# Three pairs of matmul operands placed 64 bytes off a multiple of 128 in a three-layer graph network

## The chip, the cores and the metric

The kernel runs on one core of a Trainium2 chip. The metric is the device time of one execution in microseconds, the median of several runs. TensorE is the matrix engine (PE in the profile, and PEld for its weight loads), VectorE is DVE, ScalarE is ACT, GpSimd is POOL and SyncE is SP, which issues nearly all transfers.

## The reference, cut to what matters

Sixteen graphs of 512 nodes with 256 features each go through three layers with one adjacency per graph, then a residual and a normalization over the features. All is float32.

```python
# x (16, 512, 256), adj (16, 512, 512), W1..W3 (256, 256), b1..b3 (256,)
def _gcn_layer(x, adj, W, b):
    support = jnp.einsum('bnf,fh->bnh', x, W)
    return jnp.einsum('bnm,bmh->bnh', adj, support) + b
h = relu(_gcn_layer(x, adj, W1, b1))
h = relu(_gcn_layer(h, adj, W2, b2))
out = _gcn_layer(h, adj, W3, b3)
x = x + out
return (x - mean(x, axis=-1)) / sqrt(var(x, axis=-1) + 1e-5)
```

## The kernel before, in words

Every float32 operand of a matmul is split into a high part in fp32r and a low part, also fp32r, that holds the rest; a product is three matmuls (`three_passes`, L288 to L292): high times high, high (stationary) times low (moving), low times high. A matmul has a stationary operand of 128 x 128, which a weight load brings into the array, and a moving operand of 128 partitions by 256 or 512 columns. The profile names the moving operand first and the stationary one second, so `acc_c<-s_hi,adjT_hi` has s3_hi moving and adjT_hi stationary. Buffers are named without their number, so that s_hi may be s2_hi or s3_hi.

TensorE works off six blocks in each step of a loop over the graphs, written by hand for graph b and its successor (`step`, L417 to L423):

- `aggregate(b+1)`: 24 matmuls of 512 columns. x_hi and x_lo are stationary, the transposed adjacency (adjT_hi, adjT_lo) is moving.
- `hidden2(b)`: 24 of 512. The second support (s2_hi, s2_lo) is stationary, adjT moving.
- `dense1(b+1)`: 12 of 512. W1 (w_hi, w_lo) is stationary, axT moving.
- `support3(b)`: 24 of 256. The second layer's transposed output (h2T_hi, h2T_lo) is stationary, W3 moving.
- `support2(b+1)`: 24 of 256. The first layer's transposed output (h1T_hi, h1T_lo) is stationary, W2 moving.
- `output(b)`: 48 of 256. adjT is stationary, the third support (s3_hi, s3_lo) is moving.

Behind each block ScalarE copies the PSUM banks to the high part (L476, or L482 and L485 with bias and relu), and VectorE makes the low part from the difference (L571). TensorE waits for the low parts with semaphores: the supports wait for each half of h2T_lo or h1T_lo (L356), the half with k = 1 being wanted 6 matmuls into the block, and output for both halves of s3_lo (L391). VectorE also transposes the next adjacency in 32 x 32 squares and does the normalization; GpSimd makes x_lo, adds b3 to x and computes 1/sqrt.

SBUF tensors are allocated one behind the other in the order in which `sb` (L50) is called. The addresses within a partition, from the built program: every tensor from ident (16512) to y2 (183936) starts at a multiple of 128; b1_col, b2_col and the small tensors behind them take a multiple of 32 bytes each, and the former two 64 bytes together. Slices of an operand that a matmul reads are multiples of 512 bytes from its start.

| tensors | address before | modulo 128 | address after | modulo 128 |
|---|---|---|---|---|
| w_hi, w_lo | 24192, 30336 | 0 | the same | 0 |
| adjT_hi0 to adjT_lo2 | 65152 to 106112 | 0 | the same | 0 |
| x_hi, x_lo, axT_hi, axT_lo | 126592 to 138880 | 0 | the same | 0 |
| h1T_hi, h1T_lo | 142976, 147072 | 0 | 163520, 167616 | 64 |
| h2T_hi, h2T_lo | 151168, 155264 | 0 | 171712, 175808 | 64 |
| s2_hi, s2_lo | 159360, 163456 | 0 | 142976, 147072 | 0 |
| s3_hi, s3_lo | 167552, 171648 | 0 | 179904, 184000 | 64 |
| y0, y1, y2 | 175744 to 183936 | 0 | 151168 to 159360 | 0 |
| b1_col, b2_col | 188032, 188064 | 0, 32 | 163456, 163488 | 0, 32 |
| minus_half (first of the small tensors) | 188096 | 64 | the same | 64 |

Of the kernel before, what the change touches and what calls it, by code (L numbers as in the profile page):

```python
# [34 lines left out]
P = 128  # L35
SLOTS = 3
# [10 lines left out]
F32R = mybir.dt.float32r  # L47


def gcn_resnorm(nc, x, adj, W1, b1, W2, b2, W3, b3, out):  # L50
    B, N, F = x.shape
    MT = N // P
    FT = F // P
# [14 lines left out]
    with ExitStack() as ctx:  # L68
        def sb(name, shape, dt=F32):
            return ctx.enter_context(nc.sbuf_tensor(name, shape, dt))  # L70
# [19 lines left out]
        x_lo = sb("x_lo", [P, MT, F], F32R)  # L90
        axT_hi = sb("axT_hi", [P, FT, N], F32R)
        axT_lo = sb("axT_lo", [P, FT, N], F32R)
        h1T_hi = sb("h1T_hi", [P, FT, N], F32R)
        h1T_lo = sb("h1T_lo", [P, FT, N], F32R)
        h2T_hi = sb("h2T_hi", [P, FT, N], F32R)
        h2T_lo = sb("h2T_lo", [P, FT, N], F32R)
        s2_hi = sb("s2_hi", [P, MT, F], F32R)
        s2_lo = sb("s2_lo", [P, MT, F], F32R)
        s3_hi = sb("s3_hi", [P, MT, F], F32R)
        s3_lo = sb("s3_lo", [P, MT, F], F32R)  # L100
        y = [sb(f"y{s}", [P, MT, F]) for s in range(SLOTS)]
        b1_col = sb("b1_col", [P, FT])
        b2_col = sb("b2_col", [P, FT])
        minus_half = sb("minus_half", [P, PER_BANK])
        stats = sb("stats", [P, MT, 6])
        mean_sum = sb("mean_sum", [P, MT])
# [632 lines left out]
```

## Time and profile before

| | |
|---|---|
| median of 3 runs | 423.56 us (423.3 to 423.61) |
| profiled execution | 423.42 us, its span 421.6 us |
| busy share | PE 97%, PEld 88%, DVE 73%, ACT 41%, POOL 24% |
| TensorE clock granted | 0.995 of full over the span |
| data moved | 35.06 MB, 83 GB/s |

The span is the time from the first to the last instruction of the profiled execution; its time has about 1.8 us around it. A row of the profile gives the line in the code, the engine, the operation, output and inputs, the shapes, and busy time with the mean of one instruction. Matmuls are pipelined: their durations (0.28 us for 256 columns) overlap, and the time that one takes from the next is the distance of their starts.

### The profile page before, as it was taken

What the parts mean: (1) busy time and instruction counts of PE and PEld (TensorE: products, weight loads), DVE (VectorE), ACT (ScalarE), POOL (GpSimd) and SP (SyncE); (2) the same over time, 40 slices, a digit from 0 to 9 for tenths busy, and PEclk for the clock granted to TensorE, in tenths of its full rate; (3) what the DMA queues carried; (4) which work ended last, traced back from release to release, by engine and by line L of the source; (5) the groups of instructions that cost most, each with busy time, mean ns of one, the idle gap of its engine ahead of it and who ended that gap; (6) DMA issues with size and microseconds to landing.
All of it is one profiled execution on the core that took longest, in us unless ns stands there. A gap on an engine that the chain in (4) does not pass through costs nothing.

```text
span 421.6 us, 6953 instructions
## 1 busy us (share of the span) xinstructions
PE 410.4 (97%) x2533; PEld 368.9 (88%) x2533; DVE 308.6 (73%) x653; ACT 173.7 (41%) x292; POOL 102.6 (24%) x76
## 2 busy tenths in 40 slices
PE   7899999999999999999999999999999999999993
PEld 4789989898898989989898898989989898998993
DVE  3645877959688695977959687795977869685556
ACT  3626263352625516163352625426163451625230
POOL 3042212323023232212323122232302223121022
PEclk9999999999999999999999999999999999999997
DMA  7784063170714517053260804417062361101003
GB/s 231 214 160 71 1 143 58 52 147 25 155 19 117 82 50 149 9 141 50 76 123 25 171 3 123 76 50 149 25 143 33 101 101 42 57 2 50 2 2 100
DMA packets 135805, 35.06 MB, mean 83 GB/s; under 512 B 117104, under 2 KB 134768, under 8 KB 135792
## 3 DMA queue, kind: packets, MB, share of 16 engines
q1 hardware_dynamic: 135648, 34.74, 37.0%
q8 instruction: 9, 0.15, 0.1%
q10 hardware_dynamic: 144, 0.13, 0.1%
q14 instruction: 4, 0.03, 0.0%
HBM read 26.48 MB, written 8.39 MB: 83 GB/s over the span
## 4 chain that ended last, share of the span: by engine, by line
PE 92%; DVE 2%; DMA 2%; SPq 1%; issue 1%; POOL 1%; ACT 0%; DVEq 0%; POOLq 0%
PE acc_b L290 10%; PE acc_b L292 10%; PE acc_b L291 10%; PE acc_c L290 10%; PE acc_c L292 10%; PE acc_c L291 10%; PE acc_a L292 5%; PE acc_a L291 5%; PE acc_a L290 5%; PE acc_a L328 5%; PE acc_a L329 5%; PE acc_a L332 5%; DMA adj_raw<-in_adj 2%; DVE y L652 1%; POOL x_lo L240 1%
## 5 line engine op out<-in xcount | busy, mean ns | idle before, releaser
L240 POOL TENSOR_TENSOR x_lo<-x_rows,x_hi 128x1024 fp32r<-128x1024 f32 x15 | 36.2, 2413 | 160.9 <-DVE x_hi L598 150.4
L290 PE MATMUL acc_c<-s_hi,adjT_hi 128*128 128x256 f32 x248 | 70.2, 283 | 0.1
L291 PE MATMUL acc_c<-s_lo,adjT_hi 128*128 128x256 f32 x248 | 70.2, 283 | 0.0
L292 PE MATMUL acc_c<-s_hi,adjT_lo 128*128 128x256 f32 x248 | 70.2, 283 | 0.0
L476 ACT ACTIVATE axT_hi<-acc_a 128x512 fp32r<-128x512 f32 x32 | 19.2, 599 | 106.6 <-PE acc_a L292 105.4
L255 POOL TENSOR_TENSOR rstd<-var_eps,minus_half 128x2 f32<-128x2 f32 (+1 forms) x34 | 24.8, 730 | 148.2 <-DVE var_eps L626 143.9
L469 ACT ACTIVATE adjT_hi<-turned 128x512 fp32r<-128x512 f32 x62 | 36.6, 598 | 55.9 <-DVE turned L554 50.1
L652 DVE TENSOR_SCALAR y<-y,mean,rstd 128x256 f32<-128x256 f32 x60 | 50.8, 888 | 4.7 <-POOL rstd L255 4.7
L290 PE MATMUL acc_b<-adjT_hi,s_hi 128*128 128x512 f32 x128 | 49.8, 389 | 0.0
L291 PE MATMUL acc_b<-adjT_lo,s_hi 128*128 128x512 f32 x128 | 49.8, 389 | 0.0
L292 PE MATMUL acc_b<-adjT_hi,s_lo 128*128 128x512 f32 x128 | 49.8, 389 | 0.0
L290 PEld LDWEIGHTS acc_c<-s_hi,adjT_hi 128*128 128x128 f32 x248 | 47.6, 192 | 0.3 <-issue 0.3
L291 PEld LDWEIGHTS acc_c<-s_lo,adjT_hi 128*128 128x128 f32 x248 | 47.6, 192 | 0.0
L292 PEld LDWEIGHTS acc_c<-s_hi,adjT_lo 128*128 128x128 f32 x248 | 47.6, 192 | 0.0
L571 DVE TENSOR_TENSOR h2T_lo<-acc_b,h2T_hi 128x512 fp32r<-128x512 f32 x32 | 22.1, 691 | 28.5 <-ACT h2T_hi L485 28.5
L560 DVE TENSOR_TENSOR adjT_lo<-turned,adjT_hi 128x512 fp32r<-128x512 f32 x62 | 40.0, 685 | 2.8 <-ACT adjT_hi L469 0.8
L571 DVE TENSOR_TENSOR s_lo<-acc_b,s_hi 128x512 fp32r<-128x512 f32 x32 | 20.6, 686 | 25.4 <-ACT s_hi L476 25.4
L328 PE MATMUL acc_a<-adjT_hi,x_hi 128*128 128x512 f32 x96 | 37.7, 392 | 1.2 <-POOL x_lo L274 1.0
L247 POOL TENSOR_TENSOR x_rows<-x_rows,b_rows 128x1024 f32<-128x1024 f32 x16 | 38.2, 2389 | 0.0
L571 DVE TENSOR_TENSOR h1T_lo<-acc_c,h1T_hi 128x512 fp32r<-128x512 f32 x32 | 22.1, 691 | 21.4 <-ACT h1T_hi L485 21.4
L329 PE MATMUL acc_a<-adjT_hi,x_lo 128*128 128x512 f32 x96 | 37.6, 391 | 0.0
L290 PE MATMUL acc_b<-w_hi,h1T_hi 128*128 128x256 f32 x128 | 36.4, 285 | 0.4 <-DVE h1T_lo L571 0.4
(83 smaller groups left out, 968.8 us busy)
## 6 DMA issues: line engine op xcount, KB each, us to landing
adj_raw<-in_adj SPq DMA_DIRECT2D x60, 256.0 KB, 4.5
out_y<-y SPq DMA_DIRECT2D x31, 256.0 KB, 2.2
x_rows<-in_x SPq DMA_DIRECT2D x15, 512.0 KB, 3.6
adj_raw<-in_adj SPq DMA_DIRECT2D x1, 1024.0 KB, 7.7
w_raw<-in_W SPq DMA_DIRECT2D x3, 256.0 KB, 4.4
x_rows<-in_x SPq DMA_DIRECT2D x4, 128.0 KB, 4.1
b_rows<-in_b SPq DMA_DIRECT2D x1, 512.0 KB, 12.7
out_y<-y SPq DMA_DIRECT2D x1, 128.0 KB, 2.1
```

The costliest lines, as they stand in the source:

```text
L240: nc.gpsimd.tensor_tensor(x_lo[:], x_rows[s][:], x_hi[:].bitcast(F32), ALU.subtract).then_inc(x_lo_ready, 1)
L247: nc.gpsimd.tensor_tensor(x_rows[s][:], x_rows[s][:], b3_rows[:], ALU.add).then_inc(x_biased, 1)
L255: nc.gpsimd.tensor_tensor(rstd[:, mine], var_eps[:, mine], minus_half[:, :len(tiles)], ALU.pow).then_inc(rstd_ready, 1)
L290: nc.tensor.matmul(acc, st_hi, mv_hi, start=start, stop=False)
L291: nc.tensor.matmul(acc, st_hi, mv_lo, start=False, stop=False)
L292: return nc.tensor.matmul(acc, st_lo, mv_hi, start=False, stop=stop)
L328: nc.tensor.matmul(acc[:], hi, adjT_hi[s][:, k], start=k == 0, stop=False)
L329: nc.tensor.matmul(acc[:], lo, adjT_hi[s][:, k], start=False, stop=False)
L469: nc.scalar.activation(adjT_hi[u % SLOTS][:, k], source[:], ACT.Copy).then_inc(adjT_hi_ready, 1)
L560: nc.vector.tensor_tensor(adjT_lo[s][:, k], source[:], adjT_hi[s][:, k].bitcast(F32), ALU.subtract).then_inc(adjT_lo_ready, 1)
L571: nc.vector.tensor_tensor(lo[half], acc[half][:], hi[half].bitcast(F32), ALU.subtract).then_inc(lo_ready, 1)
L652: last = nc.vector.tensor_scalar(y[s][:, n], y[s][:, n], mean[:, n:n + 1], rstd[:, n:n + 1], ALU.subtract, ALU.mult)
```

## The change

The order of allocation changes, and nothing else. s2, y, b1_col and b2_col now come ahead of h1T, h2T and s3. As the two bias columns take 64 bytes together, the six tensors behind them (h1T, h2T and s3, high and low) start 64 bytes past a multiple of 128. The sequence of instructions is the same on all five engines.

```diff
--- before.py
+++ after.py
@@ -90,17 +90,17 @@
         x_lo = sb("x_lo", [P, MT, F], F32R)
         axT_hi = sb("axT_hi", [P, FT, N], F32R)
         axT_lo = sb("axT_lo", [P, FT, N], F32R)
+        s2_hi = sb("s2_hi", [P, MT, F], F32R)
+        s2_lo = sb("s2_lo", [P, MT, F], F32R)
+        y = [sb(f"y{s}", [P, MT, F]) for s in range(SLOTS)]
+        b1_col = sb("b1_col", [P, FT])
+        b2_col = sb("b2_col", [P, FT])
         h1T_hi = sb("h1T_hi", [P, FT, N], F32R)
         h1T_lo = sb("h1T_lo", [P, FT, N], F32R)
         h2T_hi = sb("h2T_hi", [P, FT, N], F32R)
         h2T_lo = sb("h2T_lo", [P, FT, N], F32R)
-        s2_hi = sb("s2_hi", [P, MT, F], F32R)
-        s2_lo = sb("s2_lo", [P, MT, F], F32R)
         s3_hi = sb("s3_hi", [P, MT, F], F32R)
         s3_lo = sb("s3_lo", [P, MT, F], F32R)
-        y = [sb(f"y{s}", [P, MT, F]) for s in range(SLOTS)]
-        b1_col = sb("b1_col", [P, FT])
-        b2_col = sb("b2_col", [P, FT])
         minus_half = sb("minus_half", [P, PER_BANK])
```

## Rows read from the trace of the kernel before

**Rows 1.** The page: span, and TensorE's busy time and share.
```profile
span 421.6 us, 6953 instructions
PE 410.4 (97%) x2533; PEld 368.9 (88%) x2533; DVE 308.6 (73%) x653; ACT 173.7 (41%) x292; POOL 102.6 (24%) x76
```

**Rows 2.** The page: the chain that ended last, by engine.
```profile
PE 92%; DVE 2%; DMA 2%; SPq 1%; issue 1%; POOL 1%; ACT 0%; DVEq 0%; POOLq 0%
```

**Rows 3.** Windows, TensorE: length, busy (instructions), granted clock, DMA share, GB/s.
```profile
199.46:204.93 5.47, 5.47 (x26) 1.00 0.14 48
204.93:210.37 5.44, 5.44 (x25) 1.00 0.27 78
210.37:213.09 2.72, 2.72 (x13) 1.00 1.10 240
213.09:215.96 2.87, 2.87 (x25) 1.00 1.08 170
215.96:218.84 2.88, 2.88 (x26) 1.00 0.59 93
218.84:224.60 5.76, 5.76 (x50) 1.00 0.00 0
```

**Rows 4.** Groups by form, first pass of each 256-column block (L291, L292 alike).
```profile
L290 PE MATMUL acc_c<-s_hi,adjT_hi 128*128 128x256 f32 x248 | 70.2, 283 | 0.1
L290 PE MATMUL acc_b<-w_hi,h1T_hi 128*128 128x256 f32 x128 | 36.4, 285 | 0.4 <-DVE h1T_lo L571 0.4
L290 PE MATMUL acc_a<-w_hi,h2T_hi 128*128 128x256 f32 x128 | 36.1, 282 | 0.0
L290 PE MATMUL turned<-s_hi,adjT_hi 128*128 128x256 f32 x8 | 2.3, 283 | 0.0
```

**Rows 5.** Timeline of weight loads: start, duration; TensorE restarts at 20.71.
```profile
20.71 0.19 PEld L290 LDWEIGHTS acc_b<-w_hi,h1T_hi 128*128 128x128 f32 x1 [0.59 <-DVE h1T_lo L571]
20.82 0.19 PEld L291 LDWEIGHTS acc_b<-w_lo,h1T_hi 128*128 128x128 f32 x1
...
21.06 0.19 PEld L290 LDWEIGHTS acc_b<-w_hi,h1T_hi 128*128 128x128 f32 x1
```

**Rows 6.** Timeline of matmuls where the number of columns changes.
```profile
213.09 0.28 PE L290 MATMUL acc_a<-w_hi,h2T_hi 128*128 128x256 f32 x1
213.21 0.28 PE L291 MATMUL acc_a<-w_lo,h2T_hi 128*128 128x256 f32 x1
213.32 0.28 PE L292 MATMUL acc_a<-w_hi,h2T_lo 128*128 128x256 f32 x1
...
224.60 0.40 PE L328 MATMUL acc_a<-adjT_hi,x_hi 128*128 128x512 f32 x1
...
225.99 0.39 PE L328 MATMUL acc_a<-adjT_hi,x_hi 128*128 128x512 f32 x1
```

**Rows 7.** Timeline of matmuls behind the stop ahead of the last graph's output.
```profile
409.39 0.28 PE L291 MATMUL acc_c<-s_lo,adjT_hi 128*128 128x256 f32 x1
...
410.34 0.28 PE L290 MATMUL turned<-s_hi,adjT_hi 128*128 128x256 f32 x1
...
411.90 0.28 PE L291 MATMUL turned<-s_lo,adjT_hi 128*128 128x256 f32 x1
```

**Rows 8.** Weight loads of the opening transposes: timeline of seven, and their group.
```profile
18.45 0.79 PEld L309 LDWEIGHTS turned<-ident,adj_raw 128*128 128x128 f32 x7
...
L309 PEld LDWEIGHTS turned<-ident,adj_raw 128*128 128x128 f32 x16 | 1.8, 140 | 1.4 <-DMA adj_raw<-in_adj 1.3
```

**Rows 9.** Timeline of VectorE: the last low part of h2T, h1T and s3.
```profile
211.90 0.69 DVE L571 TENSOR_TENSOR h2T_lo<-acc_b,h2T_hi 128x512 fp32r<-128x512 f32 x1 [0.94 <-ACT h2T_hi L485]
...
214.62 0.69 DVE L571 TENSOR_TENSOR h1T_lo<-acc_c,h1T_hi 128x512 fp32r<-128x512 f32 x1 [0.67 <-ACT h1T_hi L485]
...
216.44 1.29 DVE L571 TENSOR_TENSOR s_lo<-acc_a,s_hi 128x512 fp32r<-128x512 f32 x2 [0.53 <-ACT s_hi L476]
```

## The prediction

> **What bounds the kernel now.** I read the page first. TensorE is busy for 97% of the span and no other engine is near it [rows 1], and the chain of work that ended last is 92% TensorE, spread evenly over the lines of its matmuls [rows 2]. So the matmuls themselves are the bound, and the question is what sets the time from one matmul to the next. The windows view, cut at the six blocks of one middle step, answers it [rows 3]. The step is 25.14 us, and the reader should see that busy time equals the length of every window: TensorE never stops inside a step. Each full window counts one or two matmuls that only reach into it, so I take the program's own counts: 24, 24 and 12 matmuls of 512 columns in 5.47, 5.44 and 2.72 us, which is 228, 227 and 227 ns each, and 24, 24 and 48 of 256 columns in 2.87, 2.88 and 5.76 us, which is 120 ns each. The granted clock is 1.00 throughout, so it has nothing to give back.
>
> At the full clock of 2.4 GHz a matmul that takes one column a cycle needs 213.3 ns for 512 columns and 106.7 ns for 256. Both widths therefore run 13.3 ns over that. This surplus is the only thing in the block that an address could touch: the data, the counts and the shapes stay.
>
> **What the change does, part by part.** No instruction is added, removed or reordered on any engine. Which matmuls see a new relation between the start of the stationary operand and that of the moving operand? The third support is moving against the transposed adjacency (output), and the transposed outputs of the two layers are stationary against W2 and W3 (the two dense products of 256 columns). All three are the 256-column blocks, and all of them. In the whole run that is 3 x 248 + 3 x 8 = 768 matmuls of the output, 3 x 128 = 384 for each support, together 1536 [rows 4]. In the 512-column blocks both operands stay where they were relative to each other modulo 128, so those blocks keep their 227 ns: cost nothing, gain nothing.
>
> Per matmul the price of a 64-byte shift isn't in the trace, because before the change every operand of every fp32r matmul starts at a multiple of 128. But the trace shows whether the weight load and the stream of the moving operand disturb each other at all, and by how much that varies:
>
> - With nothing streaming, one weight load follows the next after 0.11 us (20.71, 20.82); once matmuls stream, loads come 0.12 us apart (20.82, 21.06: two steps in 0.24) [rows 5].
> - The first 256-column matmul behind a block of 512 gives way sooner: 213.09, 213.21 and 213.32 are two steps in 0.23 us, 115 ns each, against 120 later. These two steps have the same operands' alignment as all that follow [rows 6].
> - After a stop, eight steps run from 409.39 to 410.34, which is 119 ns; the following 13 steps (410.34 to 411.90) are back at 120 [rows 7]. So a stretch may run a little faster for a while and then falls into the 120 again.
> - In the other direction, the first six steps of a 512-column block that follows a 256-column one take 1.39 us (224.60 to 225.99), 232 ns each against 227 [rows 6]. Something was lost there that isn't lost in the steady state.
>
> The reading I take is that load and stream meet in the memory, that the surplus of 13.3 ns is partly made of such meetings, and that it depends on how the two are placed against each other in time. A 64-byte offset changes where they meet. The two ends for the price of one 256-column matmul follow from rows. The best is the pace at which only the load is in the way: seven loads of the opening transposes take 0.79 us, and with 0.14 us for one load six steps are 0.65, 108 ns each [rows 8]; that is 12 ns less, 1536 x 12 = 18.4 us. The near end is 0. Between these, the transients [rows 6, 7] lie at 115 to 119 ns with the same operands; they are nearest in kind, and I take their middle, 117 ns, 3 ns less than now: 1536 x 3 = **4.6 us**. The upper end, above nothing, is the disturbed pace [rows 6], 5 ns more (232 less 227) for each: + 7.7 us.
>
> The gain must also reach the end. Each of the three blocks waits for data made beside the block ahead of it. The second h2T_lo ends at 212.59 (211.90 + 0.69) and is first read 6 matmuls after 213.09, at 213.81: 1.2 us to spare. The second h1T_lo ends at 215.31 and is wanted at 215.96 + 0.72 = 216.68: 1.4 us. s3_lo ends at 217.73 and is wanted at 218.84: 1.1 us [rows 3, 9]. A block of 24 that gets faster by 3 ns each takes 0.07 us of this, and at the best end 0.29 us, so no new wait appears; 1.1 us is also the cover that hides VectorE's and ScalarE's writes to the moved tensors, should these get slower. They would have to lose over 1 us in a chain of some 2.5 us. The moved tensors y are still at multiples of 128, and their stores are as before.
>
> The sum against the profiled execution: its time of 423.42 us is 1.82 over its span, and the span falls from 421.6 to 417.0, which makes 418.8. The median of the three runs is 0.14 above the profiled one, so I forecast **419.0 us**, 1.1% faster.
>
> **The rule that speaks against it.** The weight loads' own length hardly moves: 0.19 us both alone and in the stream [rows 5]. The Trainium skill's page "TensorE: Matmul & The Clock Gate", section "Step-by-step: what each phase is for", says that TensorE has two independent read ports of SBUF and that loading the next weights takes nothing from the running matmul; "SBUF — State Buffer", section "Who interferes with whom", adds that TensorE never waits on anyone. By that rule the sum is 0 and the time stays at 423.6; by the rows on the transients it is 4.6 us. This is the first rival below.
>
> **The rivals.**
> 1. *No change, 423.6 us, chance 0.32.* The 13.3 ns are a fixed price of an fp32r matmul with its own weights. For it: they are the same for both widths, the same for all operands, and do not depend on what VectorE, ScalarE or the DMA queues do at the time (the DMA share goes from 1.10 to 0.00 over the 256-column blocks, the pace stays [rows 3]). Also, if load and stream only pass each other, they meet as often from any start. Against it: 115 and 232 ns in the transients [rows 6] are no fixed price. It holds as long as the pace moves by under 0.55 ns (0.85 us over 1536).
> 2. *The whole surplus goes, 405 to 410 us, part of the forecast's side, 0.13.* If all meetings in the 256-column blocks end, the pace is 108 ns [rows 8]: 423.6 - 18.4 = 405.2. For it: with 256 columns load and stream are equally long, so nothing else hides a delay. Against it: the transposes are 128 columns wide and not fp32r, so part of the surplus may belong to the kind.
> 3. *Slower, chance 0.20.* The offset puts the two into a worse steady relation: the stream always arrives where the load is. The place is the same three blocks, the price 5 ns each [rows 6], the time 423.6 + 7.7 = 431.3; it decides from 0.55 ns per matmul on. For it: the rows show such a state exists, and a steady one was never tried at an offset. Against it: in 256-column blocks no stretch is slower than 120, several are faster [rows 6, 7], so the present state looks like the poor one.
>
> **How the numbers follow.** A measurement of this kernel tells about 0.2% (0.85 us) from no change. The forecast, that the pace of the 256-column blocks falls by an amount between nothing and 12 ns, has 0.48, of which 0.35 lies from 410 to 422.7 and 0.13 below (rival 2); its own range is 405 to 422.7. No change has 0.32 and slower 0.20. For 8 in 10 I take all of the forecast's side down to 109 ns (1536 x 11 = 16.9, 406.7, rounded to 406.5), the case of no change, and the mild part of slower up to 2 ns (+3.1, 426.7, rounded to 426.5); this leaves out some 0.15 on the slow side and 0.03 on the fast one.
>
> **What would show it.** In the profile after, the two windows of 24 and the one of 48 matmuls of 256 columns should be 2.81, 2.81 and 5.62 us long, the three of 512 columns should stay at 5.47, 5.44 and 2.72, and a step should take 24.85. Start to start in the timeline should be 117 ns; a pace of 120 proves rival 1, one above it rival 3. If the 512-column blocks change, the reason is another one than the relation modulo 128. If TensorE shows waits for h1T_lo, h2T_lo or s3_lo inside a step, my slack was wrong; if DVE's or ACT's writes to the moved tensors lengthen from 0.69 us, the move costs them, hidden or not.

## The result and the profile after

The changed kernel takes 420.7 us (median of 6 runs, 420.39 to 421.13) against 423.65 us for the kernel before on the same chips (6 runs). The ratio is 0.9928, 95% interval 0.9916 to 0.9941: 3 us or 0.7% faster. The forecast was 419.0 us.

First the page of the changed kernel, as [rows 1, 2] of before: span, busy time, and the chain that ended last.

```profile
span 419.0 us, 6953 instructions
PE 408.6 (98%) x2533; PEld 366.8 (88%) x2533; DVE 308.9 (74%) x653; ACT 173.7 (41%) x292; POOL 102.6 (24%) x76
...
PE 95%; DVE 2%; DMA 1%; issue 0%; ACT 0%; SPq 0%; POOL 0%; DVEq 0%
```

The same number of instructions, the same bound, and a span 2.6 us shorter. Where the time went is seen in the windows of TensorE over the same middle step as in [rows 3] (aggregate, hidden2, dense1, support3, support2, output; length, busy, instructions, granted clock, DMA share, GB/s).

```profile
198.23:203.70 5.47, 5.47 (x26) 1.00 0.14 47
203.70:209.14 5.44, 5.44 (x25) 1.00 0.24 73
209.14:211.86 2.72, 2.72 (x13) 1.00 1.04 243
211.86:214.69 2.83, 2.83 (x25) 1.00 1.16 183
214.69:217.52 2.83, 2.83 (x26) 1.00 0.59 93
217.52:223.17 5.65, 5.65 (x50) 1.00 0.00 0
```

The three blocks of 512 columns are unchanged to a hundredth. The two supports went from 2.87 and 2.88 to 2.83 us and the output from 5.76 to 5.65: 118 ns a matmul in place of 120. A step takes 24.94 us in place of 25.14, and 15 steps give the 3.0 us. The two profiled spans differ by 2.6 us only, as the loop begins later in the changed kernel's profile (first aggregate at 23.62 in place of 23.40 us) and 0.15 us more pass behind VectorE's last sum (5.54 in place of 5.39 us).

The rows that wait behind the blocks, VectorE's low parts (as [rows 9]):

```profile
210.67 0.69 DVE L571 TENSOR_TENSOR h2T_lo<-acc_b,h2T_hi 128x512 fp32r<-128x512 f32 x1 [0.82 <-ACT h2T_hi L485]
...
213.39 0.69 DVE L571 TENSOR_TENSOR h1T_lo<-acc_c,h1T_hi 128x512 fp32r<-128x512 f32 x1 [0.67 <-ACT h1T_hi L485]
...
215.17 1.29 DVE L571 TENSOR_TENSOR s_lo<-acc_a,s_hi 128x512 fp32r<-128x512 f32 x2 [0.49 <-ACT s_hi L476]
```

Writing to a tensor 64 bytes off costs VectorE nothing: 0.69 and 1.29 us as before; ScalarE's writes of the high parts take 0.60 us each in both kernels. s3_lo is ready at 216.46 and wanted at 217.52, so 1.06 us remain.

One thing was not foreseen. The last graph of the same run has another pace. The timeline of its support3:

```profile
404.09 0.28 PE L291 MATMUL acc_a<-w_lo,h2T_hi 128*128 128x256 f32 x1
...
405.22 0.28 PE L292 MATMUL acc_a<-w_hi,h2T_lo 128*128 128x256 f32 x1
```

Ten steps lie between these two rows, in 1.13 us: 113 ns each, with the same operands at the same distances as the 118 ns of the loop. So a placement doesn't have one pace; here it has two steady ones, each of which lasts through whole blocks. The 118 is a pace of its own and no mixture: in the trace's nanoseconds the steps inside the loop's 256-column blocks are 117 to 119 ns, those of the last graph, once settled, 113 or 114.

### The profile page after: what moved, and what is told of

It reads as the page before. It is cut to its first block, busy times and chain, and to the rows that moved or that the text cites. A ratio compares the mean times of both kernels' runs of the same rounds, so it can differ in the third digit from the quotient of the medians.

```text
span 419.0 us, 6953 instructions
## 1 busy us (share of the span) xinstructions
PE 408.6 (98%) x2533; PEld 366.8 (88%) x2533; DVE 308.9 (74%) x653; ACT 173.7 (41%) x292; POOL 102.6 (24%) x76
## 4 chain that ended last, share of the span: by engine, by line
PE 95%; DVE 2%; DMA 1%; issue 0%; ACT 0%; SPq 0%; POOL 0%; DVEq 0%
PE acc_b L290 11%; PE acc_b L292 10%; PE acc_b L291 10%; PE acc_c L290 10%; PE acc_c L292 10%; PE acc_c L291 10%; PE acc_a L328 5%; PE acc_a L329 5%; PE acc_a L292 5%; PE acc_a L290 5%; PE acc_a L332 5%; PE acc_a L291 5%; DMA x_rows<-in_x 1%; DVE y L652 1%; DVE stats L638 0%
## 5 line engine op out<-in xcount | busy, mean ns | idle before, releaser
L291 PE MATMUL acc_c<-s_lo,adjT_hi 128*128 128x256 f32 x248 | 69.2, 279 | 0.0
L292 PE MATMUL acc_c<-s_hi,adjT_lo 128*128 128x256 f32 x248 | 69.2, 279 | 0.0
L292 PE MATMUL acc_b<-adjT_hi,s_lo 128*128 128x512 f32 x128 | 49.8, 389 | 0.0
L291 PE MATMUL acc_b<-adjT_lo,s_hi 128*128 128x512 f32 x128 | 49.8, 389 | 0.0
L290 PEld LDWEIGHTS acc_c<-s_hi,adjT_hi 128*128 128x128 f32 x248 | 46.5, 188 | 0.5 <-issue 0.4
L292 PEld LDWEIGHTS acc_c<-s_hi,adjT_lo 128*128 128x128 f32 x248 | 46.6, 188 | 0.0
L291 PEld LDWEIGHTS acc_c<-s_lo,adjT_hi 128*128 128x128 f32 x248 | 46.5, 187 | 0.0
L554 DVE STREAM_TRANSPOSE turned<-adj_raw 128x512 f32<-128x512 f32 x56 | 36.6, 698 | 0.0
```

The lines of the kernel that those rows point to most:

```text
L290: nc.tensor.matmul(acc, st_hi, mv_hi, start=start, stop=False)
L291: nc.tensor.matmul(acc, st_hi, mv_lo, start=False, stop=False)
L292: return nc.tensor.matmul(acc, st_lo, mv_hi, start=False, stop=stop)
L554: nc.vector.transpose(turned[k % 2][:], adj_raw[s][:, k]).then_inc(squares_turned, 1)
```

## The experiments

In each kernel only the places of x, axT, s2, h1T, h2T, s3 and y in SBUF change; the computation is whole in all of them. Unused tensors named pad shift what follows. The diffs are against the changed kernel, unless said otherwise. In the table at the end of this section "distance" is the start of the moving operand less that of the stationary one, in bytes modulo 256; the reason for 256 comes out of the runs. In every pair one of the two is the weights or the adjacency, and these stay at 128 modulo 256 in all layouts. Ratios are to the kernel before, run on the same chip.

**Aligned again, in the new order.**

```diff
         b2_col = sb("b2_col", [P, FT])
+        pad1 = sb("pad1", [P, 16])
         h1T_hi = sb("h1T_hi", [P, FT, N], F32R)
```

> The order of allocation is that of the changed kernel, with one unused tensor of 64 bytes ahead of h1T, so that h1T, h2T and s3 are back at multiples of 128. Theory (the relation of the two operands modulo 128 sets the pace): 120 ns per 256-column matmul again, 423.6 us. Rival (the new order as such, y and s2 at other places, or any distance other than a multiple of 512): 118 ns stays, 420.7 us.

Measured: 424.69 us, ratio 1.0013 (1.0002 to 1.0024). The windows of a middle step:

```profile
199.94:205.44 5.50, 5.50 (x26) 1.00 0.14 48
205.44:210.88 5.44, 5.44 (x25) 1.00 0.26 73
210.88:213.60 2.72, 2.72 (x13) 1.00 1.03 240
213.60:216.49 2.89, 2.89 (x25) 1.00 1.17 183
216.49:219.37 2.88, 2.88 (x26) 1.00 0.56 89
219.37:225.13 5.76, 5.76 (x50) 1.00 0.00 0
```

The 256-column blocks are back at 120 ns. The gain comes from the 64 bytes and not from the order of the tensors. Only the mean is that of before, though: in the trace's nanoseconds the steps of the kernel before are 120 each, and here they go round 118, 120 and 122. At 128 modulo 256 the matmuls don't meet in the same way as at 0.

**Only the supports moved.** Half of the change: s3 stands ahead of y again, at a distance of 0.

```diff
         s2_lo = sb("s2_lo", [P, MT, F], F32R)
+        s3_hi = sb("s3_hi", [P, MT, F], F32R)
+        s3_lo = sb("s3_lo", [P, MT, F], F32R)
         y = [sb(f"y{s}", [P, MT, F]) for s in range(SLOTS)]
...
-        s3_hi = sb("s3_hi", [P, MT, F], F32R)
-        s3_lo = sb("s3_lo", [P, MT, F], F32R)
```

> One half of the change: only h1T and h2T are 64 bytes off, s3 is back at a distance of 0. Theory (each pair has the pace of its own distance): both supports at 117.8 ns, output at 120; 768 x 2.2 = 1.7 us, half of the gain of the change, 421.9 us. Rival (the blocks hang together, and the state in which the supports run is carried into output): output at some other pace, between 113 and 123 ns.

Measured: 422.13 us, ratio 0.9966 (0.9952 to 0.9979). The windows of support3, support2 and output:

```profile
212.55:215.38 2.83, 2.83 (x25) 1.00 1.26 199
215.38:218.21 2.83, 2.83 (x26) 1.00 0.47 74
218.21:223.97 5.76, 5.76 (x50) 1.00 0.00 0
```

The supports keep 118 ns, the output is at 120 again, and half of the gain is left. The parts add up here.

**32 and 96 bytes in place of 64.** The same line as in the first experiment, with `[P, 24]` for 32 and `[P, 8]` for 96.

> h1T, h2T and s3 start 32 bytes past a multiple of 128 in place of 64. Theory: another relation, another steady pace, between 113 and 120 ns; 413 to 423.6 us. Rival (only which half of 128 bytes counts): as at 0, 120 ns and 423.6 us, or as at 64, 118 ns and 420.7 us.

> h1T, h2T and s3 start 96 bytes past a multiple of 128. Theory: a pace of its own between 113 and 120 ns, not that of 32 if the order in which the two meet counts. Rival (which half counts): the same pace as at 64, 118 ns and 420.7 us; 32 would then be as 0.

Measured: 421.68 us at 32, ratio 0.9953 (0.9936 to 0.9971), and 422.03 us at 96, ratio 0.9958 (0.9943 to 0.9972). Windows of support3, support2 and output, first for 32:

```profile
212.00:214.88 2.88, 2.88 (x25) 1.00 1.11 175
214.88:217.75 2.87, 2.87 (x26) 1.00 0.64 101
217.75:223.39 5.64, 5.64 (x50) 1.00 0.00 0
```

and for 96:

```profile
212.79:215.61 2.82, 2.82 (x26) 1.00 1.15 180
215.61:218.42 2.81, 2.81 (x26) 1.00 0.63 100
218.42:224.18 5.76, 5.76 (x50) 1.00 0.00 0
```

At 32 the output gains and the supports don't; at 96 it is the other way round. In the supports the moved tensor is stationary, in the output it is moving, so the sign of the distance turns between them. With the distance as moving less stationary both runs agree: 32 modulo 128 gives 117.4 ns, 96 gives 120. Read this way it counts which of the two is ahead. Another reading fits the same rows: each tensor's own start counts, and a moved stationary operand wants another one than a moved moving operand. As the weights and the adjacency never move, no run here tells the two readings apart; "distance" is the shorter way to write both.

**All pairs 64 bytes apart.** y, b1_col and b2_col go ahead of x_hi, so that x, axT and s2 are 64 bytes off too.

```diff
+        y = [sb(f"y{s}", [P, MT, F]) for s in range(SLOTS)]
+        b1_col = sb("b1_col", [P, FT])
+        b2_col = sb("b2_col", [P, FT])
         x_hi = sb("x_hi", [P, MT, F], F32R)
...
-        y = [sb(f"y{s}", [P, MT, F]) for s in range(SLOTS)]
-        b1_col = sb("b1_col", [P, FT])
-        b2_col = sb("b2_col", [P, FT])
```

> x, axT and s2 are moved 64 bytes too, so every pair of operands in all six blocks is 64 bytes apart. Theory: the 512-column blocks also get a little faster, by up to the same 2 ns each, 960 matmuls, 2 us: 418.7 us; if the 256-column blocks are entered in a better relation they may run at 113 ns as they do in the last graph, 7 us more. Rival (only where the load is as long as the stream can the relation matter): 227 ns stays and the time is 420.7 us.

Measured: 422.83 us, ratio 0.9976 (0.9966 to 0.9986). The windows of one whole step, and then of the three 256-column blocks of the next one:

```profile
200.01:205.61 5.60, 5.60 (x26) 1.00 0.13 47
205.61:211.21 5.60, 5.60 (x25) 1.00 0.29 76
211.21:213.97 2.76, 2.76 (x13) 1.00 1.00 229
213.97:216.72 2.75, 2.75 (x25) 1.00 1.15 180
216.72:219.44 2.72, 2.72 (x26) 1.00 0.66 104
219.44:224.88 5.44, 5.44 (x50) 1.00 0.00 0
...
238.83:241.66 2.83, 2.83 (x25) 1.00 1.20 189
241.66:244.49 2.83, 2.83 (x26) 1.00 0.58 92
244.49:250.14 5.65, 5.65 (x50) 1.00 0.00 0
```

My expectation for the 512-column blocks was wrong in its sign: aggregate and hidden2 rise from 227 to 233 ns (5.60 over 24). And the 256-column blocks take turns: one graph at 113 ns (5.44 over 48), the next at 118. They pass their state on from support3 to support2 and output, and it is settled in the first matmuls of support3, behind dense1.

**Three layouts that were to hold the 512-column blocks at one distance each.** The order behind b2_col in each, a number being a pad in bytes: in the first 32, h1T, h2T, 32, x, axT, s2, 32, s3; in the second h1T, h2T, s3, 32, x, s2, 64, axT; in the third h1T, h2T, s3, 32, axT, 64, x, s2.

> h1T and h2T 96 bytes and s3 32 bytes past a multiple of 128, all else at 0, so that in all three 256-column blocks the moving operand starts 32 bytes behind the stationary one modulo 128. Theory (only moving less stationary, modulo 128, counts): all three run at the 117.3 ns that 32 gave the output and 96 gave the supports; 1536 x 2.7 = 4.1 us less than before, 419.6 us. Rival (each tensor's own address counts, output likes 32 and the supports 96 by accident): the same here, since each has its own liking; it would differ only if the blocks disturbed each other. So the run also tells whether the parts add up.

> The 256-column blocks stay at 64; in the 512-column blocks the moving operand now starts 32 bytes behind the stationary one (x and s2 at 96, axT at 32). Theory: their pace depends on it too; at 64 it was 233.3 ns, 6.7 above the 226.7 at 0, and 32 may be on either side, 220 to 233 ns; each ns is 960 matmuls, 1 us. The other state of entry can put the 256-column blocks at 113 ns in place of 118, up to 7 us less. Rival (64 was a special case of 512): 226.7 and 118 ns stay, 420.7 us.

> As the run before with 96 in place of 32 (x and s2 at 32, axT at 96). Theory: a pace of its own, 220 to 233 ns; 256-column blocks at 118 or 113 ns by the state in which dense1 leaves the array. Rival: 226.7 and 118 ns stay, 420.7 us.

Measured: 425.80 us, ratio 1.0047 (1.0034 to 1.0061); 424.47 us, ratio 1.0023 (1.0004 to 1.0041); 420.42 us, ratio 0.9908 (0.9873 to 0.9943). The first should have been 419.6 us by the theory that only the distance modulo 128 counts: x, axT and s2 were at a multiple of 128 from their partners as before, and yet their blocks slowed down. (A partner is the other operand of the same matmul.) Its first three windows:

```profile
200.64:206.21 5.57, 5.57 (x26) 1.00 0.14 47
206.21:211.80 5.59, 5.59 (x25) 1.00 0.26 87
211.80:214.60 2.80, 2.80 (x13) 1.00 0.92 205
```

The pads had slid x, axT and s2 by 128 bytes modulo 256, in the two others too, where the intended distances of 32 and 96 became 160 and 96 modulo 256. These slowed the 512-column blocks as well (5.6 us for 24), and the third holds all graphs at 113 ns in the 256-column blocks, while the second takes turns, and so does the first, less far (5.70 and 5.64 us for the output).

**Only axT at 64, with the same slip.**

> The changed kernel with axT moved to 64 too, so that dense1, the block ahead of the 256-column ones, is the only 512-column block at 64. Theory (the steady pace of the 256-column blocks is chosen on entry, by what dense1 leaves): some or all graphs run them at 113.3 ns; if all, 384 + 384 + 768 times 4.4 ns is 6.8 us, less 192 x 3 to 6.7 ns of dense1 (0.6 to 1.3 us): 414.6 us; if every other one, 418 us. Rival (what happens at the entry is forgotten in a few matmuls): 118 ns everywhere and dense1 3 to 7 ns slower, 421.3 to 422 us.

Measured: 419.52 us, ratio 0.9901 (0.9867 to 0.9935). Layout behind b2_col: axT, h1T, h2T, s3, 64 bytes, x, s2. x and s2 had come to a distance of 128 modulo 256, and aggregate and hidden2 took 5.60 us each; but all graphs ran their 256-column blocks at 113 ns (2.74, 2.72 and 5.44 us). Two runs were made to separate what these results mix.

**Everything 128 bytes off.** The kernel before, with one pad.

```diff
+        pad1 = sb("pad1", [P, 32])
         x_hi = sb("x_hi", [P, MT, F], F32R)
```

> The kernel before with 128 unused bytes ahead of x_hi, so that x, axT, h1T, h2T, s2 and s3 all are 128 bytes off the weights and the adjacency, and still at multiples of 128. Theory after the last runs (the 512-column blocks do not have a period of 128 bytes): they go from 227 to 233 ns, 960 x 6.6 = 6.3 us, the 256-column blocks stay at 120: 429.9 us. Rival (only the distance modulo 128 counts, and the slow 512-column blocks came from something else): 423.6 us.

**A probe of 32 and 256 bytes.** Layout behind b2_col: h1T, h2T, s3, 480 bytes, x, axT, 224 bytes, s2.

> A probe of three distances in the 512-column blocks at once, the 256-column ones staying at 64: x and axT 32 bytes off their partners, s2 256 bytes. Theory: hidden2, with 256, is at 226.7 if the period is 256 bytes and at 233 if it is 512; aggregate and dense1, with 32, are at 228 to 234 ns. Rival (512-column blocks are slow as soon as anything in the layout but the present one is used): 233 ns in all three. Time 421 to 424 us by the state of the 256-column blocks.

Measured: 427.60 us, ratio 1.0081 (1.0066 to 1.0097), and 417.82 us, ratio 0.985 (0.9835 to 0.9866). The windows of aggregate, hidden2 and dense1, with all at 128:

```profile
201.53:207.11 5.58, 5.58 (x27) 1.00 0.13 47
207.11:212.67 5.56, 5.56 (x25) 1.00 0.24 77
212.67:215.47 2.80, 2.80 (x14) 1.00 1.10 245
```

and in the probe:

```profile
197.73:203.33 5.60, 5.60 (x26) 1.00 0.13 42
203.33:208.77 5.44, 5.44 (x25) 1.00 0.27 68
208.77:211.57 2.80, 2.80 (x13) 1.00 1.05 251
```

A distance of 128 bytes is slow for 512 columns, and 256 bytes is as fast as 0 in hidden2, next to two blocks that are slow, at 224 (aggregate) and 32 (dense1). So for these blocks the pattern doesn't repeat at 128 bytes, and the one block tried at 256 bears out a period of 256. The run at 128 came out 2.3 us better than expected, since its blocks are at 232 and not 233 ns (5.58 and 5.56) and its output at 5.71 us.

**The combination.** axT joins h1T, h2T and s3 at 64; x and s2 stay at 0.

```diff
-        axT_hi = sb("axT_hi", [P, FT, N], F32R)
-        axT_lo = sb("axT_lo", [P, FT, N], F32R)
...
         b2_col = sb("b2_col", [P, FT])
+        axT_hi = sb("axT_hi", [P, FT, N], F32R)
+        axT_lo = sb("axT_lo", [P, FT, N], F32R)
         h1T_hi = sb("h1T_hi", [P, FT, N], F32R)
```

> The changed kernel with axT moved 64 bytes too, and x and s2 at the same place modulo 512 as the adjacency (in the run before with axT at 64 they had slipped by 128). Theory (entry chooses the state; 512-column blocks want a distance of 0 modulo 256 or 512): aggregate and hidden2 at 226.7 ns, dense1 at 229, all 256-column blocks at 113.3: 24.69 - 0.38 = 24.5 us a step, 420.7 - 96 x 4.4 ns x 15 + 12 x 2.2 ns x 15 = 414.8 us. Rival (a slow aggregate and hidden2 are what leads into the fast state): 226.7 and 118 ns, dense1 a little slower, 421 us.

Measured: 415.12 us, ratio 0.9787 (0.9773 to 0.98), the fastest of all. The windows of a middle step:

```profile
196.48:201.95 5.47, 5.47 (x26) 1.00 0.10 34
201.95:207.39 5.44, 5.44 (x25) 1.00 0.25 72
207.39:210.16 2.77, 2.77 (x13) 1.00 1.03 254
210.16:212.90 2.74, 2.74 (x26) 1.00 0.96 151
212.90:215.62 2.72, 2.72 (x27) 1.00 0.94 148
215.62:221.06 5.44, 5.44 (x51) 1.00 0.00 0
```

Support3, support2 and output stand at exactly the distances of the changed kernel, and run at 113 in place of 118 ns, because dense1 ahead of them is at another distance. dense1 pays 0.05 us for it. This pair of kernels shows that moving axT alone can choose the state; a slow aggregate or hidden2 isn't needed for it. The distance of dense1 isn't all that decides, however: at the same 64 bytes in dense1 and the same distances behind it, the layout with all pairs at 64 takes turns. There every second graph runs at the other pace, with the same code and the same distances, and the buffers go round in threes, not in twos; so it seems that something of the state in which one graph ends lives on through the three 512-column blocks. And hidden2, which stands ahead of half an output near the end of the run, leads into 118 ns in the combination as well (24 matmuls in 2.83 us).

All layouts side by side: distances modulo 256, and window lengths of a middle step in us.

| layout | agg., hidden2 | dense1 | supports | output | agg. | hid. | d1 | s3 | s2 | out | step |
|---|---|---|---|---|---|---|---|---|---|---|---|
| before | 0, 0 | 0 | 0 | 0 | 5.47 | 5.44 | 2.72 | 2.87 | 2.88 | 5.76 | 25.14 |
| changed | 0, 0 | 0 | 192 | 64 | 5.47 | 5.44 | 2.72 | 2.83 | 2.83 | 5.65 | 24.94 |
| supports only | 0, 0 | 0 | 192 | 0 | 5.46 | 5.44 | 2.72 | 2.83 | 2.83 | 5.76 | 25.04 |
| aligned again | 0, 0 | 0 | 128 | 128 | 5.50 | 5.44 | 2.72 | 2.89 | 2.88 | 5.76 | 25.19 |
| 32 | 0, 0 | 0 | 96 | 160 | 5.44 | 5.44 | 2.73 | 2.88 | 2.87 | 5.64 | 25.00 |
| 96 | 0, 0 | 0 | 160 | 96 | 5.45 | 5.44 | 2.72 | 2.82 | 2.81 | 5.76 | 25.00 |
| all pairs 64 | 192, 192 | 64 | 192 | 64 | 5.60 | 5.60 | 2.76 | 2.75 or 2.83 | 2.72 or 2.83 | 5.44 or 5.65 | 24.87 |
| 256-column at 32 | 128, 128 | 128 | 160 | 160 | 5.57 | 5.59 | 2.80 | 2.84 or 2.82 | 2.85 or 2.81 | 5.70 or 5.64 | 25.35 |
| 512-column at 32 | 160, 160 | 160 | 192 | 64 | 5.63 | 5.61 | 2.82 | 2.73 or 2.82 | 2.72 or 2.83 | 5.44 or 5.66 | 24.95 |
| 512-column at 96 | 96, 96 | 96 | 192 | 64 | 5.61 | 5.60 | 2.79 | 2.73 | 2.72 | 5.45 | 24.90 |
| axT at 64, slip | 128, 128 | 64 | 192 | 64 | 5.60 | 5.60 | 2.76 | 2.74 | 2.72 | 5.44 | 24.86 |
| all at 128 | 128, 128 | 128 | 128 | 128 | 5.58 | 5.56 | 2.80 | 2.87 | 2.88 | 5.71 | 25.40 |
| probe | 224, 0 | 32 | 192 | 64 | 5.60 | 5.44 | 2.80 | 2.73 | 2.72 | 5.45 | 24.74 |
| combination | 0, 0 | 64 | 192 | 64 | 5.47 | 5.44 | 2.77 | 2.74 | 2.72 | 5.44 | 24.58 |

The labels "256-column at 32", "512-column at 32" and "at 96" are those of the intention; the distance columns tell what they were. In output a distance of 64 was tried and never 192, in the supports 192 and never 64. The step is that of the first value where two are given.

## Why the prediction was right, and where it was off

**What bounds the kernel.** Right. TensorE fills the loop in every kernel here, and each change of its pace there came out in the time: 15 times the change of a step is within 0.5 us of the difference of the medians, save in the two layouts that were to hold the 512-column blocks at 32 and 96, where it is 0.8 and 0.7 us off.

**Which matmuls are touched.** Right for this change: the 512-column blocks kept 5.47, 5.44 and 2.72 us, and the 1536 of 256 columns changed. The premise under it, that the relation modulo 128 is what counts, was too simple. In the 256-column blocks it holds for the mean (0 and 128 give 119 to 120 ns, 64 in output and 192 in the supports give 118 or 113), but with 512 columns 128 bytes cost 5 ns, as the run with all at 128 shows. The change didn't meet this, since it left those pairs at 0 modulo 512.

**The price per matmul.** This is the term that was mis-sized. I took 3 ns, the middle of the transients [rows 6, 7], and got 2.2: 5.65 us over 48 is 117.7 ns, 1536 x 2.2 = 3.4 us in place of 4.6. That placement sets part of the surplus is borne out: the aligned run restored 120 ns, and 32, 64 and 96 bytes give different results, in opposite sense for stationary and moving. That load and stream meet in the memory fits this and is not shown. The transients were a fair sign that faster states exist, but my account had one pace for each placement, and the changed kernel shows two, 118 ns in the loop and 113 ns in the last graph.

**That the gain reaches the end.** Right in the loop, where no wait of TensorE appeared, and wrong for the last graph, which my slack, read in a middle step, left out. Its support3 and output, 72 matmuls at 113 ns, save 0.5 us against 120 ns by themselves, and nothing of that arrives: there VectorE is the bound. The rows of VectorE's first and last sum of the four tiles, in the changed kernel:

```profile
409.87 0.41 DVE L636 TENSOR_TENSOR y<-acc_c,x_rows 128x256 f32<-128x256 f32 x1
...
413.46 0.41 DVE L636 TENSOR_TENSOR y<-acc_c,x_rows 128x256 f32<-128x256 f32 x1
```

and in the kernel before:

```profile
412.62 0.41 DVE L636 TENSOR_TENSOR y<-acc_c,x_rows 128x256 f32<-128x256 f32 x1
...
416.21 0.41 DVE L636 TENSOR_TENSOR y<-acc_c,x_rows 128x256 f32<-128x256 f32 x1
```

Both take 3.59 us from the first to the last, at VectorE's own pace of 1.2 us a tile, so what the matmuls gain between these two rows is not seen. Ahead of the first it is the same: from support3's first matmul to this row 6.59 us pass in the changed kernel and 6.58 before, as VectorE is still at the low part of s3 and the normalization of the graph before. The 15 steps of the loop at 0.20 us are 3.0 us, and the medians differ by 2.95.

**Rival 1 and the rule of the two read ports.** Refuted: the pace moved by 2.2 ns and the time by 2.95 us. (In what spoke for this rival the DMA share over the 256-column blocks goes from 1.08 to 0.00; the 1.10 is dense1's [rows 3].) The Trainium skill's page "TensorE: Matmul & The Clock Gate", section "Step-by-step: what each phase is for", has loading the next weights take nothing from the running matmul; here the same instructions with other addresses differ by up to 7 ns of 120. Even where only the stationary operand moves, the stream is set back: with x 64 bytes off, aggregate goes from 227 to 233 ns, although a load is over in 0.19 us. That speaks for the load disturbing the stream; that it does so at the read ports isn't shown. The rule as a forecast of the time failed, and the measurement decides.

**Rival 2, the whole surplus.** Not reached. The best pace is 113.3 ns (5.44 over 48), 6.7 over the 106.7 of the columns, and no layout came to 108.

**Rival 3, slower.** It did not occur with this change. Steady worse states exist, in another place than it had them: no 256-column block was slower than 120 ns in the mean, but the 512-column blocks are slower at every distance tried that is not a multiple of 256, and the layout with all at 128 is 0.8% slower than before.

## What to carry to other kernels

Where TensorE is dense with fp32r matmuls that each load their own weights, the starts of the stationary and the moving operand are a free parameter, worth 2% here. With 512 moving columns keep the distance at a multiple of 256 bytes; with 256 columns try 64 bytes off, where the moving operand was at 64 in one kind of block and the stationary one in the two others. Look at the pace (start to start, or a window's length over its matmuls) in several steps, because the same addresses can run at two paces and what ran ahead has a part in which; and when tensors are reordered or a small one is added, check that the large ones behind it have not slid.

## What the runs showed of the hardware that was not expected

- Even paces, at which every step is alike, are few. With 256 columns: 113.3 and 120.0 ns, which is 6.7 and 13.3 over 106.7. With 512: 226.7, which is 13.3 over 213.3. The other steady paces are means of a short pattern that repeats: 117 to 119 ns in the changed kernel (mean 117.8), 115 to 120 in the output of the layout with 32 bytes (117.4), 231 and 236 by turns with all pairs at 64 (233.3). The 6.7 ns between the even ones are 16 cycles at 2.4 GHz, an estimate from these means; it doesn't explain the patterns.
- In the loop of every kernel with 192 in the supports and 64 in output the state is passed on from support3 to support2 and output. In the tail of the changed kernel output (64) is followed by support3 (192) without a stop, and there 118 ns turn into 113. In three layouts the state takes turns from graph to graph. A stop doesn't settle it either: in the last output, behind a wait and behind a support3 at 113 ns, ten steps take 1.13 us in the changed kernel (406.63 to 407.76) and 1.17 in the combination (403.29 to 404.46), with the same distances.
- The sign of the distance counts: 160 is fast for 256 columns where 96 is not. For dense1 64 bytes cost 0.04 to 0.05 us in 12 matmuls, 32, 96, 128 and 160 bytes 0.07 to 0.10.

What stays open is the mechanism. That load and stream meet in reading SBUF fits all of this, but no run separates reading from what happens in the array, and none moves both operands of a pair together, which would tell whether their distance counts or each one's own start modulo 256. Distances below 32 bytes were not tried, and why an entry leads to 113 or 118 ns is not explained.
